# Copied first-layer weights for single jobs, another order of the prologue, and routing operations placed singly

**Trace summary.** The page is one execution under the profiler, slowest core; times in us unless marked ns, Lnnn a source line. Parts: engine busy times, 40 slices in busy tenths (PEclk is TensorE's granted clock), DMA queues, the critical chain, the costliest instruction groups (busy, mean ns, idle before and its releaser), DMA issues.

```text
span 445.1 us, 10382 instructions
## 1 busy us (share of the span) xinstructions
PE 365.2 (82%) x3458; PEld 319.2 (72%) x3458; DVE 263.7 (59%) x682; ACT 195.2 (44%) x362; POOL 181.5 (41%) x258
## 2 busy tenths in 40 slices
PE   0736878889898986329699999999999999999990
PEld 0625767768787786318589989999889989877770
DVE  0368988799889898636815555555555554443420
ACT  1246999786966972005123333333333333322210
POOL 7315483477755873762102222222222222332121
PEclk9956899676866785558979999999999999999996
DMA  6999990001100200242432223222322222241212
GB/s 202 296 382 303 325 328 19 20 13 63 62 13 25 98 26 12 100 146 63 127 70 49 49 49 49 49 49 49 51 50 49 37 37 37 37 63 25 25 13 24
DMA packets 31144, 38.85 MB, mean 87 GB/s; under 512 B 3435, under 2 KB 27960, under 8 KB 31096
## 3 DMA queue, kind: packets, MB, share of 16 engines
q1 hardware_dynamic: 22856, 28.38, 20.5%
q0 software_dynamic: 7248, 9.72, 12.1%
q10 hardware_dynamic: 992, 0.09, 0.2%
HBM read 25.28 MB, written 12.90 MB: 86 GB/s over the span
## 4 chain that ended last, share of the span: by engine, by line
PE 62%; DVE 17%; issue 7%; DMA 5%; SPq 2%; ACT 2%; POOL 2%; POOLq 0%; DVEq 0%; ACTq 0%
PE pS L940 24%; PE pP L959 21%; PE pO L796 7%; DMA prob<-in_v_b 2%; DVE mx L1169 2%; DVE qT L1237 2%; DVE prob L1176 2%; DVE X L1211 1%; PE pP L787 1%; DVE stat L1216 1%; DVE att L1205 1%; PE pO L851 1%; PE pO L915 1%; DMA rows<-token_rows 1%; POOL token_rows L529 1%
## 5 line engine op out<-in xcount | busy, mean ns | idle before, releaser
L592 POOL DMA_INDIRECT out<-rows,blk_tok x39 | 61.0, 1564 | 174.7 <-ACT rows L725 145.7
L940 PE MATMUL pS<-probT,W 128*128 128x256 f16 (+1 forms) x1104 | 118.2, 263 | 0.0
L940 PEld LDWEIGHTS pS<-probT,W 128*128 x1104 | 99.9, 100 | 15.4 <-issue 0.3
L959 PE MATMUL pP<-W 128*128 x936 | 105.9, 273 | 3.4 <-issue 3.0
L959 PEld LDWEIGHTS pP<-W 128*128 128x128 f16 x936 | 90.8, 98 | 15.1 <-issue 4.5
L1374 DVE CAST W<-prob 128x512 f16<-128x512 f32 x78 | 33.6, 431 | 94.0 <-PE pP L959 76.6
L714 ACT ACTIVATE prob<-pS 128x512 f32<-128x512 f32 x78 | 46.7, 598 | 62.4 <-PE pS L940 62.4
L725 ACT ACTIVATE rows<-pP,blk_w 128x256 f32<-128x256 f32 x39 | 16.8, 472 | 93.3 <-PE pP L959 93.3
L1376 DVE TENSOR_TENSOR W<-prob,W 128x512 f16<-128x512 f32 x78 | 54.0, 692 | 2.7
L577 POOL TENSOR_TENSOR W<-W 128x256 f16<-128x256 f32 x72 | 46.0, 671 | 7.0 <-ACT W L702 7.0
L796 PE MATMUL pO<-vbd,probT 128*128 128x51 f32 (+1 forms) x320 | 47.3, 304 | 0.0
(11 more groups left out here) (189 smaller groups left out, 399.3 us busy)
## 6 DMA issues: line engine op xcount, KB each, us to landing
W<-in_w SPq DMA_DIRECT2D x16, 1024.0 KB, 6.0
rows<-token_rows SPq DMA_DIRECT2D x39, 132.5 KB, 2.6
X<-in_x SPq DMA_DIRECT2D x4, 512.0 KB, 9.7
out<-X SPq DMA_DIRECT2D x16, 128.0 KB, 1.8
token_rows<-W SPq DMA_DIRECT2D x8, 132.5 KB, 1.9
out<-rows,blk_tok POOLq DMA_INDIRECT x39, 4.0
token_rows<-rows,sloti POOLq DMA_INDIRECT x32, 2.9
prob<-in_wkT SPq DMA_DIRECT2D x1, 256.0 KB
```

Of the source, the lines that this page charges most:

```text
L592: pool.indirect_dma_start(out=out[:, :], out_offset=bass.IndirectOffsetOnAxis(ap=blk_tok[:, n:n + 1], axis=0), in_=yb[:, i % 2, h, :], in_ ...
L940: mm = pe.matmul(hbank[s % NS][:, m * w:(m + 1) * w], We[:, at(e), k, ws, f * P:(f + 1) * P].rearrange("p o n -> p (o n)"), xT[:, xp, k, : ...
L959: mm = pe.matmul(ybank[i % 2][:, h * D:(h + 1) * D], hidS[:, s % NS, hp, m * w + h * P:m * w + (h + 1) * P], We[:, at(e), 2 + f // (KF // ...
```

**Timings so far.**

- Median of 3 runs: 448.64 us (445.28 to 451.61)
- Profiled execution: 447.32 us, span 445.1 us
- TensorE matmul busy: 365.2 us (82%)
- VectorE busy: 263.7 us (59%)
- ScalarE busy: 195.2 us (44%)
- GpSimd busy: 181.5 us (41%)
- Chain of work that ended last: PE 62%, DVE 17%, issue 7%, DMA 5%
- Granted clock, 80 to 160 us: 0.71, 0.76, 0.60, 0.83 in stretches of 20 us
- Granted clock, 230 to 420 us: 1.00

**Reference program.**

```python
x = x + tanh(g_xattn) * attention(layernorm(x), ctx, mask)   # 2 x 1024 tokens, D = 256, 16 heads of 16, 77 keys
# the expert stage, a top-2 choice out of E = 8 experts, F = 1024:
gate_logits = xn @ gate_w                  # xn = layernorm(x)
p, idx = top_k(softmax(gate_logits), 2)
comb = sum(one_hot(idx) * p / sum(p))
h = gelu(einsum('bnd,edf->benf', xn, w1))
x = x + tanh(g_ffn) * einsum('bne,bend->bnd', comb, einsum('benf,efd->bend', h, w2))
```

**Change tried.** The first-layer weights of each single job are copied by VectorE from the expert's place, which a register names, to one of two fixed places in the room of `X`. TensorE reads the expert's number once for a job. In the prologue the keys wait for their own transfers only, the spread of the values comes after step 0, and the statistics of the three later quarters of x are divided over steps 0 and 1. The routing functions become generators, and for groups 0 and 1 one operation is issued after each large one. GpSimd's stand-in rows and the scatters of group 2 are placed otherwise, the transfers of the pads and of the rows of job 2 change order, the job table is made ahead of `split(0)`, and ScalarE issues one gelu on a single column ahead of the expert stage.

```diff
-            for i in range(EP):
-                load_rows(i)
+            load_rows(0)
+            load_rows(1)
             sp.wait_ge(blk_ready, 1)
             sp.wait_ge(dump_sent, 32)
             for e in range(E):
+                if e == E // 2:
+                    for i in range(2, EP):
+                        load_rows(i)
...
+            def scatter_while_last_tile(s, u, grp):
+                pool.wait_ge(xn2_ready, NT - 2)
+                pool.wait_ge(slots_ready, grp + 1)
+                pool.wait_ge(row_meta, grp * 2 + 2)
...
+                scatter(0, grp)
+                scatter(1, grp)
+                pool.wait_ge(xn2_ready, NT - 1)
+                scatter(2, grp, (0,))
+                deviation(s, u)
+                scatter(2, grp, (1,))
+                pool.wait_ge(xn2_ready, NT)
+                scatter(3, grp)
+
             def step(s, u, grp):
+                if s == NT + 1:
+                    stand_in_rows()
+                    stand_in_sent()
                 if s == NT + 2:
-                    stand_in_rows()
...
+                    scatter_while_last_tile(s, u, grp)
+                    return
...
+            act.activation(idle[:, :], gains[:, 0:1], ACT.Gelu_apprx_tanh)
...
-            pe.wait_ge(kv_in, 64)
+            pe.wait_ge(k_in, 32)
...
+            pe.wait_ge(v_in, 32)
...
-                pe.reg_load(ereg, blk_e[0:1, i:i + 1])
-                return pe.snap(ereg, min_val=0, max_val=E - 1)
+                pe.reg_load(ereg[i % 2], blk_e[0:1, i:i + 1])
+                return pe.snap(ereg[i % 2], min_val=0, max_val=E - 1)
 
             def up(i):
-                e = expert_of(i)
+                e = expert[i] = expert_of(i)
...
+                if i >= NP:
+                    pe.wait_ge(w1_copied, i - NP + 1)
...
-                            mm = pe.matmul(hbank[s % NS][:, m * w:(m + 1) * w],
-                                           We[:, at(e), k, ws, f * P:(f + 1) * P].rearrange("p o n -> p (o n)"),
+                            w1c = (W1s[:, i % 2, k, ws, f * P:(f + 1) * P] if i >= NP else
+                                   We[:, at(e), k, ws, f * P:(f + 1) * P].rearrange("p o n -> p (o n)"))
+                            mm = pe.matmul(hbank[s % NS][:, m * w:(m + 1) * w], w1c,
...
             def down(i):
-                e = expert_of(i)
+                e = expert[i]
...
             def step(s, u, grp):
+                nonlocal now
+                if grp is not None and grp < SPREAD and u == 2:
+                    now = share_and_slots(grp, grp * GT)
                 t, a = s - 2, u % 2
                 if live(t):
                     dve.wait_ge(s_ps, t + 1)
...
                     dve.tensor_reduce(peak, scores, AX.X, ALU.max).then_inc(max_done, 2)
+                    route()
...
+                if s == 1:
+                    statistics(2)
...
                 if isinstance(s, int) and s == 1:
                     block_diagonal_values()
-                    for c in range(1, 4):
-                        statistics(c)
-                if grp is not None and u == 0:
-                    select_experts(grp, grp * GT)
-                if grp is not None and u == 1:
-                    share_out(grp, grp * GT)
-                    give_slots(grp, grp * GT)
+                    statistics(3)
+                if s == 0:
+                    statistics(1)
...
+            def weights_copy(i):
+                if i == NP:
+                    dve.wait_ge(x1_sent, 16 * NT)
+                dve.wait_ge(h_ps, first_step[i - 1])
+                dve.reg_load(copy_reg, blk_e[0:1, i:i + 1])
+                e = dve.snap(copy_reg, min_val=0, max_val=E - 1)
+                dve.tensor_copy(W1s[:, i % 2, :, :, :].rearrange("p k s f -> p (k s f)"),
+                                We[:, at(e), 0:KD, :, :].rearrange("p o k s f -> p (o k s f)")).then_inc(w1_copied, 1)
...
+            held_table()
             xb_copy(0)
             xb_copy(1)
+            job_table()
             for i in range(NJ):
...
                 split(i)
-                if i == 0:
-                    full_table()
+                if i + 2 >= NP and i + 2 < NJ:
+                    weights_copy(i + 2)
```

More of the change, by code:

```diff
@@ L64, in flamingo_moe_block @@
     CAP = B * L + MB
-    DUMP = (E - 1) * CAP + B * L
+    DUMP = E * CAP
     GT = UNROLL
@@ L74, in flamingo_moe_block @@
     LO = H * VW
-    xs = nc.dram_tensor("token_rows", [E * CAP, RW], I32).ap()
+    xs = nc.dram_tensor("token_rows", [E * CAP + MB, RW], I32).ap()
     with ExitStack() as ctx:
@@ L137, in flamingo_moe_block @@
         named = setup_view(NU * E, "spare")[0:1, :].rearrange("p (j e) -> p j e", j=NU)
-        zrows = setup_view(RW, "spare")
+        lent["wqs"] = [wqs[:, :, :, :].rearrange("p s k n -> p (s k n)").bitcast(F32), 0]
+        zrows = setup_view(RW, "wqs")
         weighed = xn[:, :, :].rearrange("p a d -> p (a d)")[:, 0:NU * E].rearrange("p (j e) -> p j e", j=NU)
-        upto = setup_view(E * E, "spare").rearrange("p (e k) -> p e k", e=E)
+        upto = setup_view(E * E, "wqs").rearrange("p (e k) -> p e k", e=E)
         uexp, urow, srow = (probT[0:1, 4 * D + o:4 * D + o + n]
@@ L172, in flamingo_moe_block @@
         held = sb("held", [P, 1], F32)
+        idle = sb("idle", [P, 1], F32)
         mx = sb("mx", [P, 2, H], F32)
@@ L227, in flamingo_moe_block @@
         wq_in = sem("wq_in")
-        kv_in = sem("kv_in")
+        k_in = sem("k_in")
+        v_in = sem("v_in")
         small_in = sem("small_in")
@@ L302, in flamingo_moe_block @@
         blk_ready = sem("blk_ready")
+        w1_copied = sem("w1_copied")
         early_made = sem("early_made")
@@ L524, in stand_in_sent, with scatter @@
                 pool.dma_start(out[B * L:B * L + P, :], zrows[:, 0:D]).then_inc(dump_sent, 16)
-            def scatter(k, g):
-                for c in range(2):
+            def scatter(k, g, ways=(0, 1)):
+                for c in ways:
                     pool.indirect_dma_start(
@@ L543, in deviation @@
                     pool.tensor_tensor(rstd2[:, a, :], ve2[:, a, :], neghalf[:, 0:1], ALU.pow).then_inc(rstd2_done, 1)
+            def scatter_while_last_tile(s, u, grp):
+                pool.wait_ge(xn2_ready, NT - 2)
+                pool.wait_ge(slots_ready, grp + 1)
+                pool.wait_ge(row_meta, grp * 2 + 2)
+                pool.wait_ge(held_made, grp)
+                pool.tensor_tensor(held[:, :], neghalf[:, 0:1], neghalf[:, 0:1], ALU.mult).then_inc(held_made, 1)
+                scatter(0, grp)
[6 more added lines that the diff above has]
+                scatter(3, grp)
             def step(s, u, grp):
+                if s == NT + 1:
+                    stand_in_rows()
+                    stand_in_sent()
                 if s == NT + 2:
-                    stand_in_rows()
-                if grp is not None and u == 2:
+                    scatter_while_last_tile(s, u, grp)
+                    return
+                if s >= 3 * GT and s < (NT // GT + 1) * GT and u == 0:
+                    pool.wait_ge(xn2_ready, s - GT)
+                    scatter(2, s // GT - 3)
+                    scatter(3, s // GT - 3)
+                early_group = grp is not None and grp < NT // GT - 2
+                if grp is not None and u == (3 if early_group else 2):
                     pool.wait_ge(xn2_ready, min(s - GT, NT))
@@ L556, in step @@
                     scatter(0, grp)
-                    if s == NT + 2:
-                        deviation(s, u)
                     scatter(1, grp)
-                    if s == NT + 2:
-                        stand_in_sent()
-                if grp is not None and u == 3:
+                if grp is not None and not early_group and u == 3 and s != NT + 3:
                     pool.wait_ge(xn2_ready, min(s - GT, NT))
@@ L569, in step @@
                         inverse_deviation(c)
-                if s != NT + 2:
-                    deviation(s, u)
+                deviation(s, u)
                 j = s - WS
@@ L616, in _ @@
             act.activation(kTs[:, 0, :, :], kTf[:, :, :], ACT.Copy).then_inc(kT_hi, 1)
+            act.wait_ge(wq_in, 16)
+            act.activation(wqs[:, 0, :, :], wq[:, :, :], ACT.Copy, scale=QSCALE).then_inc(wq_hi, 1)
             act.wait_ge(qb_done, 1)
@@ L679, in step @@
                     weight_high(j, 0)
-                if grp is not None and u == 1:
+                if grp is not None and grp >= NT // GT - 2 and u == 1:
                     act.wait_ge(gap_ready, grp + 1)
@@ L697, in step @@
                     normalise(s + 1)
+                if grp is not None and grp < NT // GT - 2 and u == 1:
+                    act.wait_ge(gap_ready, grp + 1)
+                    act.activation(rv["odds"][:, :], rv["gap"][:, :], ACT.Exp).then_inc(exp_ready, 1)
                 j = s - WS
@@ L760, in _ @@
             mm.then_inc(v_ps, 1)
[L762 to L772, removed]
             pe.wait_ge(ident_made, 2)
```

(134 more changed lines are left out.)

18 lines of the change are left out of this document (7 added, 11 removed).

**Predicted.** What bounds the kernel was taken to change by stage: VectorE and TensorE in turn in attention, a GpSimd chain between stages, TensorE in single jobs. 3 + 2.5 + 4 + 3.5 + 7 = 20 us, less overlap: 430 us, between 421 and 441.

**Effect.** The edit saved 8.2% of the run time.

The changed kernel takes 415.76 us (median; 412.41 to 419.31), the kernel before took 450.12 us in the runs compared with it (445.28 to 451.61). By these medians it is 34 us less; the ratio is 0.918, with a 95% interval of 0.905 to 0.931. Ratios and their intervals, here and in the experiments, are formed from each kernel's fast executions alone (412.41 and 412.64 us for the changed kernel; 441.50 to 446.20 us for the kernel before in the first four experiments), while the medians are over all. The profiled execution took 412.41 us, its span is 410.4 us.

What follows compares the result with a forecast made beforehand.

Steps and rivals of the forecast that it cites:

- the single jobs: Expert stage, TensorE the limit: fixed addresses and one register read give about 1.2 us in five jobs, some gaps; 7 us.
- the prologue: Ahead of the first score maximum: statistics partly into VectorE's idle time, with the earlier start of the keys; 2.5 us.
- the early job table: Entry to expert stage: table ahead of the split, so TensorE's 3.8 us wait for job 3's rows goes; 3.5 us.
- the gaps: Single jobs: gaps of 0.5 us before the second layer, where the expert is read again; some of them go.
- The scatters and stand-in transfers: Between the stages, on GpSimd: three of eight third-group scatters remain after the last deviation; about 4 us less.
- Routing operations placed singly: Attention steps, VectorE: two groups' expert choice, 15 us as blocks, costs about half between larger operations; 3 us of 7 counted.
- The rival that the forecast named: Granted clock falls for 20 us of the expert stage (+10 us), with VectorE stalls: about 460 us; slower 0.02.
- the 12 us that the rival allowed: Attention steps: single operations stall VectorE by 1 us in twelve steps, part of the slower case, chance 0.02.
- One copy: Single jobs, VectorE: copying 4,096 values would take 3.4 us at the 512-value cast's rate; VectorE has room.

Runs made afterwards that it cites:

- the first four experiments: Changed kernel with weights read through the register (423.97 us), expert 0's weights at a fixed address (410.32), expert's number read twice (413.16), prologue order undone (421.72).

**Why the prediction was wrong in size and right in direction.**

The forecast was 430 us, from a sum of 20 us; the measured median is 415.76 us, 34 us less than before. The direction and the places were right. Three terms of the sum were too small: the single jobs, the prologue and the early job table. The main cause of the gain is that the first-layer matmuls of the single jobs no longer take their weights' address from a register.

**Single jobs, forecast 7 us, found 12.2 us.** This is the largest part of the gain. The forecast took 1.2 us from the first layer in five of seven jobs, and about 1 us for the gaps. Before, each of the last five single jobs had a period of about 7.6 us: 4.1 us for 48 first-layer matmuls, a gap of 0.5, and 2.79 us for 24 second-layer ones. After it is 5.52 us: 2.68, nothing, and 2.62. All three terms shrank, 2.1 us a job; the first two jobs, whose first layers had been faster (2.88 us in the first), gained 0.8 to 0.9 us each. With the copies made but the weights read through the register again, the 48 matmuls took 4.17 us, the stretch of the single jobs grew by 8.8 us, and the kernel took 423.97 us instead of 415.76. With a fixed address in the weights' own place, where the job's expert is ignored, they took 2.68 us as with the copy. So a register in the address of the weight load costs about 30 ns for each pair of load and matmul (4.17 us less 2.68, over 48) in these matmuls of 128 columns. With 256 columns, 48 took 5.24 us through the register, 109 ns each; no fixed address was tried there. Reading the expert's number twice cost nothing once the addresses were fixed: period 5.52 us, kernel 413.16 us. Through the register it did cost: with one read the gap was gone and the period 7.1 to 7.2 us instead of 7.6.

The failed step was to price the terms one by one and to take the best first layer seen before, 2.88 us, as the floor. It left most of the gaps (3.0 us in six jobs) and the second layer's 0.17 us a job out of the sum, and the first layer went to 2.68. Fixed addresses alone removed all three. That the cause is an instruction stream that had fallen behind is argued from this pattern; no trace shows the stream itself.

The page "TensorE: Matmul & The Clock Gate" of the Trainium skill, in "Back-to-back issue gap", gives about 81 ns a matmul as the sustained spacing of load and matmul pairs at 128 columns. The traces show 87 ns with a register in the address (4.17 us over 48) and 56 ns without one (2.68 over 48). So for fixed addresses the measurement stands against the figure of the Trainium skill. By an estimate from that figure (87 less 81 ns, over 48 matmuls) a first layer would have gained 0.3 us and not 1.5.

**Prologue, forecast 2.5 us, found 9.7 us in the profiled executions.** The forecast counted the statistics and the earlier keys together at 2.5 us. That was too little, but the two profiles overstate the gain. The last inputs of the values landed at 10.37 us instead of 11.93; over all eight traced executions they landed between 10.37 and 12.24 us, so this was not the change's doing. TensorE's pace differed as well. Counted from that landing to the first update of `X`:

| Prologue | Twelve matmuls of the first query projection | Landing to first update |
|---|---|---|
| in the profile before | 0.84 us (the next twelve 1.46) | 33.2 us |
| changed, three executions | 0.84 us | 24.9 to 25.1 us |
| changed, two executions | 1.46 us | 29.1 to 29.2 us |
| changed, statistics in one block again | 1.46 us | 32.2 us |
| changed, order undone | 1.46 us | 32.3 us |

Against the profile before, the change is worth 8.1 us at the faster pace and 4.0 at the slower. At the slower pace the statistics are worth 3.0 us and the order 3.1. The order's figure is rather too low, for with the order undone the spread of the values still ran fast, in 2.5 us instead of 4.5. Each is thus larger than the 2.5 us that the forecast had for both. With the statistics in one block again the kernel took 421.41 us, with the order undone 421.72, by the medians 5.7 and 6.0 us more than the changed one. What decides which pace an execution gets there stays open.

**Entry to the expert stage.** The scatters and stand-in transfers, forecast 4 us: 3.7 in the traces. The job table made ahead of the split of job 0, forecast 3.5 us because TensorE's wait of 3.8 us for rows would go: the stretch from job 0 to job 2 is 4.7 us shorter, and the jobs behind it 2.4 us shorter. With the table late again TensorE waited 4.63 us for rows, then ran job 2's first layer in 7.15 us instead of 5.24; the two stretches were 7.3 us longer, and the kernel took 424.56 us, 8.8 more. The wait was seen in the profile of before; the slow stretch behind it was there too (7.59 us for the 48 matmuls after it, 5.24 for the later ones; granted clock 0.50 from 224 to 228 us), and was not counted. That was a mis-sized term: 3.5 against about 7.

**Routing operations placed singly, forecast 3 us of 7.** From the first to the last update of `X` it is 132.8 us instead of 134.9. No experiment undid this part, nor the placing of the scatters. In the six executions of the experiments the same stretch, with the same placing, took 128.2 to 133.9 us. Where it was shortest, the way from the last update to job 0 was longest (18.8 and 19.2 us, otherwise 16.4 to 16.9). Both stretches together took 155.5 us before and 147.0 to 150.5 in the seven executions after, a gain of 5.0 to 8.5 us against a forecast of 7. So these two terms were about right together, and what each is worth by itself is not shown.

**The rival that the forecast named**, a lower granted clock in the expert stage, did not come: in the changed kernel it is 1.00 from 200 us on, and the mean over the run rose from 0.864 to 0.888. Nor did the single operations hold VectorE up by the 12 us that the rival allowed, for the steps together became shorter. One copy takes 1.22 us where the forecast had allowed 3.4.

**What to carry to other kernels.**

When the same kind of matmul is fast behind a long phase and slow behind a short one, suspect the instruction stream and test it before the data: here, with register addresses, 48 matmuls took 2.88 us in the first single job and 4.1 us in the later ones, and only the form of the address changed that. A copy of 1.2 us on an engine with idle time, to a place with a fixed address, can then be worth more than it costs. A wait on TensorE's path should be priced with the slow stretch behind it, and a gap that stands beside a slow phase may belong to that phase's cause.

**What the runs showed of the hardware that was not expected.**

The record of the granted clock did not explain TensorE's speed in the prologue. In the run that read the single jobs' weights through the register, which has the changed prologue, it is 1.00 from 14 to 22 us. The first two lines are its windows (start and end, then busy time and count by engine, granted clock, DMA share and GB/s), the others its timeline:

```profile
14.00:18.00 4.00, 2.97 (x19) 2.15 (x17) 2.30 (x9) 0.92 (x3) 1.38 (x4) 1.00 1.06 379
18.00:22.00 4.00, 4.00 (x20) 4.00 (x20) 2.20 (x10) 1.05 (x3) 1.03 (x2) 1.00 0.74 213
...
16.44 1.46 PE L898 MATMUL pT<-xnT,wqs 128*128 128x128 f16 x12 [1.03 <-DVE xnT L1283]
17.69 4.54 PE L807 MATMUL pP<-probT 77*128 77x102 f32 x20
```

The same two groups took 0.84 and 2.43 us in the profiled execution of the changed kernel, also with 1.00 in the record. Twelve matmuls in 1.46 us is the pace seen elsewhere where the record says 0.50, as in the profile before at 25.76 us (0.50 from 24 to 28 us). Two more of the executions had this pace under a record of 1.00. The same page of the Trainium skill, in "Seeing it yourself", warns that the clock's events in a trace have been seen to be unreliable; this run agrees. Here the duration of a known group was the better clock. The changed kernel was measured at 412.41, 412.64, 418.89 and 419.31 us; whether that is the same effect was not shown, as only the fastest of these was read in a trace.
